# Causal attention: the row maxima of the first 128-wide blocks gathered in one bank

**Profiler page.** How to read it: one execution, slowest core, us unless ns; L and a number is a source line. 1 busy time by engine, 2 the same in 40 slices (tenths; PEclk the granted TensorE clock), 3 DMA queues, 4 the chain that set the end, 5 groups by cost and what they waited for, 6 DMA issues and landing times. The chain is left out here.

```text
span 634.9 us, 15300 instructions
## 1 busy us (share of the span) xinstructions
PE 577.3 (91%) x4111; PEld 364.2 (57%) x4157; DVE 473.9 (75%) x1512; ACT 398.8 (63%) x743; POOL 310.8 (49%) x532
## 2 busy tenths in 40 slices
PE   4897899999999898999998867899999999999986
PEld 3553443443444444444443744788888888898842
DVE  8957988888888888888864886887666666666616
ACT  3790677767677676766677786555555555555524
POOL 3000644655666464534455002566877777667310
PEclk9996999999999999999999998999999999999999
DMA  7472576434433342313212440111111111112159
GB/s 216 164 236 101 167 231 219 135 89 141 130 117 116 119 135 85 118 52 117 84 62 93 135 134 11 38 50 43 48 45 45 45 45 45 45 42 49 33 150 259
DMA packets 69657, 66.49 MB, mean 105 GB/s; under 512 B 9176, under 2 KB 58856, under 8 KB 69592
## 3 DMA queue, kind: packets, MB, share of 16 engines
q1 hardware_dynamic: 64320, 55.86, 28.6%
q0 software_dynamic: 4576, 9.38, 5.2%
q10 hardware_dynamic: 712, 0.66, 0.3%
HBM read 35.55 MB, written 30.18 MB: 104 GB/s over the span
## 5 line engine op out<-in xcount | busy, mean ns | idle before, releaser
L569 DVE CUSTOM_DVE_ANT_0 b_unused<-b_max_ps,above 128x512 bf16<-128x512 f32 (+2 forms) x384 | 182.1, 510 | 28.6 <-PE b_max_ps L627 20.4
L744 ACT ACTIVATE b_probs<-b_ab_ps 128x1024 f32<-128x1024 f32 x128 | 130.5, 1021 | 65.0 <-PE b_ab_ps L651 64.5
L791 POOL TENSOR_SCALAR_AFFINE_SELECT b_probs<-b_probs 128x256 f32<-128x256 f32 (+1 forms) x320 | 107.3, 364 | 109.6 <-ACT b_probs L744 101.6
L627 PE MATMUL b_max_ps<-k_own,q_pack 128*128 128x512 bf16 (+3 forms) x494 | 119.3, 305 | 12.1 <-DVE b_row_max L569 8.7
L627 PEld LDWEIGHTS b_max_ps<-k_own,q_pack 128*128 128x128 bf16 x512 | 42.9, 98 | 103.1 <-DVE b_row_max L569 83.4
L681 PE MATMUL b_o_ps<-b_probs,v_aug 128*32 128x512 f32 (+3 forms) x1024 | 94.8, 444 | 1.3 <-POOL b_probs L791 0.8
L1371 POOL DMA_INDIRECT y_rows<-d_y,dst x71 | 70.4, 991 | 46.8 <-DVE d_y L1561 40.0
L1547 DVE TENSOR_TENSOR d_g<-d_silu,d_ps 128x512 f32<-128x512 f32 x71 | 48.8, 687 | 42.3 <-ACT d_silu L1492 26.9
L1365 POOL DMA_INDIRECT h_ring<-h_rows,src x70 | 69.1, 988 | 22.6 <-issue 18.3
L651 PE MATMUL b_ab_ps<-q_pack,k_own 128*128 128x128 bf16 (+2 forms) x360 | 71.2, 303 | 8.0 <-DVE b_row_max L569 4.9
L1498 ACT ACTIVATE d_g_hi<-d_ps 128x512 fp32r<-128x512 f32 x71 | 42.5, 598 | 39.5 <-PE d_ps L1416 39.5
(11 more groups left out here) (236 smaller groups left out, 1016.7 us busy)
## 6 DMA issues: line engine op xcount, KB each, us to landing
sums<-out_T SPq DMA_DIRECT2D x32, 256.0 KB, 2.1
q_pack<-q_rows SPq DMA_DIRECT2D x64, 98.0 KB
k_rows<-pieces SPq DMA_DIRECT2D x24, 256.0 KB, 3.0
q_rows<-pieces SPq DMA_DIRECT2D x24, 256.0 KB, 3.3
k_own<-k_rows SPq DMA_DIRECT2D x64, 96.0 KB
b_raw<-in_w_T SPq DMA_DIRECT2D x16, 256.0 KB, 3.7
scratch<-sums SPq DMA_DIRECT2D x9, 256.0 KB, 3.4
x<-in_x SPq DMA_DIRECT2D x4, 512.0 KB, 4.9
```

The costliest lines, as they stand in the source:

```text
L569: last = nc.vector.tensor_tensor_reduce(unused[:, at, c:c + n], max_ps[at][:, c:c + n], above[:, L - n:L], 1.0, -LOWEST, ALU.add, ALU.max, ...
L627: last = nc.tensor.matmul(bank[:, c:c + 128 * (i + 1)], q_pack[:, gv, j // 2, i * 128:(i + 1) * 128], k_own[:, gv, j, 0:128 * (i + 1)], st ...
L744: nc.scalar.activation(probs[:, g % 2, j // 2, 1024 * (j % 2):1024 * (j % 2 + 1)], ab_ps[:, 1024 * (j % 2):1024 * (j % 2 + 1)], ACT.Exp, s ...
L791: nc.gpsimd.affine_select(out=p, in_=p, pattern=pattern, compare_op=ALU.is_ge, fill=0.0, base=0, channel_multiplier=-1).then_inc(masked, 1)
```

**Timings so far.**

| | before |
|---|---|
| median of the runs | 636.19 us |
| profiled execution, time | 636.63 us |
| its span | 634.9 us |
| PE busy, whole span | 577.3 us (91%) |
| DVE busy | 473.9 us (75%) |
| ACT busy | 398.8 us (63%) |
| POOL busy | 310.8 us (49%) |
| masked maxima on DVE (L569) | 182.1 us, 384 instructions |
| plain maxima on DVE (L563) | 44.3 us, 64 instructions |

**Task.**

```python
scores = jnp.einsum('bhqd,bhkd->bhqk', q, k) / np.sqrt(DK)
causal = jnp.tril(jnp.ones((Lx, Lx), dtype=bool))
scores = jnp.where(causal[None, None], scores, -jnp.inf)
attn = jax.nn.softmax(scores, axis=-1)
out = jnp.einsum('bhqk,bhkd->bhqd', attn, v)
```

**Patch.** The blocks with i = 0 leave the fills that they shared with the i = 2 blocks. The four of a unit make an eleventh fill of their own, at columns 0, 128, 256 and 384, in the order of heads 0, 2, 1, 3, masked by TensorE and reduced by one plain maximum with four results. With an odd number of fills, the bank of a fill now depends on the unit's parity too. The slot order has one more f, between c3 and p0, and the projection's place among the fills moves by one.

```diff
 FILLS = [f for a in (0, 2) for f in (
-    [(a, 3, 0)], [(a, 2, 0), (a, 0, 384)],
-    [(a + 1, 3, 0)], [(a + 1, 2, 0), (a + 1, 0, 384)],
+    [(a, 3, 0)], [(a, 2, 0)],
+    [(a + 1, 3, 0)], [(a + 1, 2, 0)],
     [(a, 1, 0), (a + 1, 1, 256)])]
+FILLS.append([(j, 0, 128 * n) for n, j in enumerate((0, 2, 1, 3))])
 NF = len(FILLS)
...
-SLOT_ORDER = "a0 f a1 f t w0 f f c0 c1 w1 f f a2 f w2 f a3 f c2 c3 p0 p1 w3 f".split()
-PROJECT_AFTER = 8
+SLOT_ORDER = "a0 f a1 f t w0 f f c0 c1 w1 f f a2 f w2 f a3 f c2 c3 f p0 p1 w3 f".split()
+PROJECT_AFTER = 9
...
         def masked_by_pe(parts):
 
-            return all(i == 1 for _, i, _ in parts)
+            return all(i < 2 for _, i, _ in parts)
...
-                    at = f % 2
+                    at = (f + par) % 2
                     if masked_by_pe(parts):
-                        last = nc.vector.reduce_max(row_max[:, par, :, parts[0][0] // 2, 1],
-                                                    max_ps[at][:].rearrange("p (j n) -> p j n", j=2), AX.X)
+                        if parts[0][1] == 1:
+                            last = nc.vector.reduce_max(row_max[:, par, :, parts[0][0] // 2, 1],
+                                                        max_ps[at][:].rearrange("p (j n) -> p j n", j=2), AX.X)
+                        else:
+                            last = nc.vector.reduce_max(row_max[:, par, :, :, 0],
+                                                        max_ps[at][:].rearrange("p (a b n) -> p a b n", a=2, b=2), AX.X)
...
-                bank = max_ps[f % 2]
+                bank = max_ps[(f + gv) % 2]
```

**Forecast.** The prediction took TensorE as the tighter of two nearly full engines in the attention stage. It summed 636.2 + 6.4 (mask products) - 4.8 (VectorE's saving) + 1.4 (projection slots) = 639.2 us, range 632.5 to 643.5 us.

**Outcome.** Slower: a run takes 1.9% more time than it did.

The changed kernel takes 649.02 us (median of four runs, 648.55 to 650.46) against 636.81 us for the kernel before (now the median of four runs, 636.16 to 638.05): the ratio is 1.0188, with a 95% interval of 1.0168 to 1.0208. It is slower by 12.2 us. The profiled execution took 648.55 us, its span is 646.8 us (before: 636.63 and 634.9 us).

A forecast was written before the change was run, and what follows sets the result against it.

The forecast's parts named there:

- The direction: Whole kernel: slower, 639.2 us after 636.2, by 0.5%; chance 0.53 of slower by over 0.3%.
- the price of the added products on TensorE: TensorE, each unit: four added 128-wide mask products at about 0.05 us, 0.2 us more, 6.4 us over 32 units.
- VectorE's saving: VectorE, each unit: one 0.69 us maximum replaces four of 0.21 us; 0.15 us less, 4.8 us over 32, some becoming waiting.
- the tenth fill's new place: Seven projection slots: a fill precedes the projection, whose second half waits for one more maximum; 0.2 us each, 1.4 us.
- one more hand-over per unit: Between TensorE and VectorE, each unit: one added hand-over on top of the mask products, given no size.
- The rival that it named: Most units: VectorE sets the pace, its 4.8 us return whole, mask products fall into TensorE's waits; about 631.6 us; no separate chance.

**Why the prediction was wrong.**

It forecast 639.2 us, slower by 0.5%; measured were 649.0 us, slower by 1.9%, outside the range of 632.5 to 643.5 us. The direction held, and so did the price of the added products on TensorE. The step that failed is what it made of the waits between the two engines: it took VectorE's saving off the time, and it put the tenth fill's new place at nothing outside the slots with a projection.

**The main cause.** The loss has two parts of similar size. TensorE got four mask products per unit, and it stops longer in each unit because the tenth fill now follows too soon on the eighth, whose bank it needs. In a plain unit, 8.12 us before and 8.65 us after, the 0.53 us are 0.23 us of products and 0.30 us of stopping: two stops of 0.29 us together became two of 0.59 us. The mask products: with them left out, the changed kernel took 643.3 us for 649.0; and with VectorE made quick by maxima over a quarter of the keys, the changed kernel is 5.3 us (0.21 us per plain unit) above the other. The place of the fill: moving only it in the kernel before cost 7.1 us, 636.3 to 643.5 us.

**The mask products cost 0.05 us each, 6.4 us in all.** This held: 5.7 us when they alone were taken out (4.9 us when each kernel is set against its own runs of the kernel before), and 5.3 us between the two kernels when all maxima go over a quarter of the keys. The trace shows the eleventh fill's products 0.05 to 0.06 us apart at the full clock. The Trainium skill, "TensorE: Matmul & The Clock Gate", section "Wait — 56ns, not 53.3ns?", has 55.6 ns from start to start for back-to-back matmuls of 128 columns once the array is warm; the trace agrees, here with a weight load ahead of each. The prediction also named one more hand-over per unit and gave it no price; the runs show none of its own, since with VectorE made quick the two plain units differ by the mask products alone.

**VectorE saves 0.15 us per unit, 4.8 us in all, taken off the sum.** This step failed. The prediction said that some of it would turn into waiting, and took off all of it. The saving is real (the new maximum took the expected 0.69 us, and VectorE was busy 465.8 us for 473.9), but none of it came off the unit. Of the stops of TensorE in a plain unit before, one of 0.15 us stood behind a maximum that the change shortened (that of the fourth fill), and one of 0.14 us behind one that stays at 0.69 us (the fifth fill's, a plain pair). With the first gone, TensorE came to the second that much sooner and stopped there 0.30 us. This is read from the timelines; no run shortened that one maximum alone. In the changed kernel the fifth fill starts at 87.65, its maximum at 88.19, and the seventh fill, in the same bank, at 88.94:

```profile
87.65 0.28 PE L632 MATMUL b_max_ps<-k_own,q_pack 128*128 128x256 bf16 x1
...
88.19 0.69 DVE L565 TENSOR_REDUCE b_row_max<-b_max_ps 128x2 f32<-128x512 f32 x1 [0.27 <-PE b_max_ps L635]
88.21 0.60 PE L656 MATMUL b_ab_ps<-q_pack,k_own 128*128 128x512 bf16 x3
...
88.94 0.34 PE L632 MATMUL b_max_ps<-k_own,q_pack 128*128 128x384 bf16 x1
```

In the kernel before the same two fills start at 85.80 and 87.09. The sixth fill (86.29) starts 0.15 us later than the last mask ahead of it asks for (86.09 and its own 0.05), and the seventh 0.58 us after a2 (86.51), where 0.43 to 0.44 us would do:

```profile
85.80 0.28 PE L627 MATMUL b_max_ps<-k_own,q_pack 128*128 128x256 bf16 x1
...
86.09 0.22 PE L630 MATMUL b_max_ps<-above_bf,ident_bf 128*128 128x128 bf16 x1
...
86.29 0.39 PE L627 MATMUL b_max_ps<-k_own,q_pack 128*128 128x512 bf16 x1
...
86.34 0.69 DVE L563 TENSOR_REDUCE b_row_max<-b_max_ps 128x2 f32<-128x512 f32 x1
86.51 0.60 PE L651 MATMUL b_ab_ps<-q_pack,k_own 128*128 128x512 bf16 x3
...
87.09 0.39 PE L627 MATMUL b_max_ps<-k_own,q_pack 128*128 128x384 bf16 x2
```

1.29 us from fill to fill in both, whatever VectorE saved elsewhere.

**The tenth fill's new place costs something only in the seven slots with a projection, 1.4 us.** This step failed too, and is the larger miss. The new place brings a stop of 0.29 us in every plain unit, because w3, the last group of the weighing, no longer stands between the eighth fill and the tenth; moving that fill alone cost 7.1 us. The projection slots lengthened by 0.51 us, about as much as the plain ones, so no added cost of the projection shows.

**What two fixes together do.** Putting the tenth fill back behind w3 alone gave 645.0 us, leaving the eleventh fill's mask products out alone 643.3 us, and both 643.8 us. The gains do not add. With the fill late, the tenth and eleventh fill stand next to each other, and only the eleventh and the scores a0 cover the tenth's bank on its way to the next unit's first fill: 1.38 us of turn against 1.0 us of work. So with eleven fills and no added product the kernel took some 7 us more than the kernel before in both orders tried. In the early order this is the place of the tenth fill and not the eleventh fill: ten fills with the tenth early took 643.5 us as well. An order with TensorE work on both sides of the tenth and the eleventh fill, and a third bank, were not tried. How the 12.2 us split over the slots with statistics or projection was not followed instruction by instruction.

**The rival that it named**, that VectorE sets the pace and its 4.8 us come back whole, for a kernel of 631.6 us (636.2 less 4.8 is 631.4), did not occur, though its premise is half true: with all maxima cut to a quarter the kernel before fell from 637.5 to 615.3 us. The path crosses VectorE, through single maxima and not through the sum of them.

**What to carry to other kernels.**

With two buffers between two engines, sum neither engine's busy time: for each fill write down the producer's work until it needs that bank again and compare it with the bank's turn (fill, consumer's instruction, both hand-overs). A shorter consumer instruction helps only at a fill where the turn is the longer; a new fill, or one moved, costs the difference wherever it leaves less work between two uses of a bank. Repeat this for the gaps that the edit leaves, since a stop that is removed can return at the next short gap. It did so twice here: from the sixth fill to the seventh, and by half from the tenth to the next unit's first.

The Trainium skill, "Perfetto Trace Analysis", section "Identifying Performance Opportunities", says that the same gap repeating on the engine that should be full can mean too little PSUM for the next tile. The stop before the tenth fill, 0.29 us in every plain unit, fits this; the trace has it as 0.41 us of idle time on the weight loads' row. No run gave the fills a third bank.

**What the runs showed of the hardware.**

In these traces a bank's turn is far longer than the maximum in it: 1.29, 1.33 and 1.38 us from the start of a fill to the start of the next in the same bank, with 0.69 us in VectorE. In the changed kernel's 1.33 us, 0.58 pass from the start of the fill to that of the maximum, and 0.06 from the end of the read-back to the next fill. Most of such a stop is not seen as idle: the matmul ahead counts as busy until its modelled end, so the stop of 0.29 us before the tenth fill left 0.13 us between the rows of PE (90.98 to 91.11), and 0.41 us before its weight load. A plain maximum over 512 columns took 0.69 us with two results and with four.
